# Longer clock-keeping spins, another TensorE order at two pipeline heads, and six row numbers read at once

### What is the reference?

```python
gate_weights = softmax(einsum('bld,de->ble', x, gate_W) + gate_b)
topk_vals, topk_idx = top_k(gate_weights, 2)
boost = x
for i in range(2):                       # the two choices, one after the other
    eo = expert(topk_idx[:, :, i])(boost)    # relu(boost @ W1[e] + b1[e]) @ W2[e] + b2[e]
    outs.append(eo)
    boost = boost + 0.5 * eo             # only after the first
fused = sum(topk_vals[:, :, i:i + 1] * outs[i] for i in range(2))
out = layer_norm(x + fused) ...          # and an outer norm with residual
```

### What does the change do?

SyncE reads the numbers of the first six tiles of the first choice into registers at once, ahead of their loads, where it read one before each load. The spins ahead of the first choice go from 16 to 25. In the first choice the order of TensorE becomes second(s), hidden(s + 2), turn(s + 3), where it was second(s), turn(s + 3), hidden(s + 2), and its head begins turn 0, hidden 0, turn 1, hidden 1, turn 2, second 0 (before: turn 0, turn 1, hidden 0, turn 2, hidden 1, second 0). In the second choice only the head changes: second 0 and second 1 come before turn 3, and turn 2 stands between them. The lists of the other engines stay.

```diff
+    READ_AHEAD = 6
...
             sp.wait_ge(s_eid, 1)
-            for s in range(SLOT_TILES):
+            tile = values(mybir.EngineType.SP, tid[0:1, 0, 0:READ_AHEAD], NO_TILE)
+            for s in range(READ_AHEAD):
+                load_row(0, s, tile[s], rows2[:, s, 2 * C:], s_in2)
+            for s in range(READ_AHEAD, SLOT_TILES):
                 tile = values(mybir.EngineType.SP, tid[0:1, 0, s:s + 1], NO_TILE)
                 load_row(0, s, tile[0], rows2[:, s, 2 * C:], s_in2)
...
-            keep_clock_up(16)
+            keep_clock_up(25)
...
-            tile_pipeline([(0.55, turn), (1.86, hidden), (3.47, lambda s: second(s, first_expert[s]))])
+            tile_pipeline([(-1.8, turn), (-0.9, hidden), (0.5, lambda s: second(s, first_expert[s]))])
             keep_clock_up(28)
-            tile_pipeline([(3.72, lambda s: turn(SLOT_TILES + s)), (5.12, lambda s: hidden(SLOT_TILES + s)),
-                           (6.64, lambda s: second(SLOT_TILES + s, second_expert[s]))])
+
+            def turn2(s):
+                turn(SLOT_TILES + s)
+
+            def hidden2(s):
+                hidden(SLOT_TILES + s)
+
+            def second2(s):
+                second(SLOT_TILES + s, second_expert[s])
+
+            turn2(0)
+            turn2(1)
+            hidden2(0)
+            hidden2(1)
+            second2(0)
+            turn2(2)
+            second2(1)
+            tile_pipeline([(6.72, lambda s: turn2(s + 3), SLOT_TILES - 3),
+                           (7.12, lambda s: hidden2(s + 2), SLOT_TILES - 2),
+                           (8.64, lambda s: second2(s + 2), SLOT_TILES - 2)])
```

### What did one profiled run look like?

How to read it: one execution, slowest core, us unless ns; L and a number is a source line. 1 busy time by engine, 2 the same in 40 slices (tenths; PEclk the granted TensorE clock), 3 DMA queues, 4 the chain that set the end, 5 groups by cost and what they waited for, 6 DMA issues and landing times.

```text
span 163.7 us, 3439 instructions
## 1 busy us (share of the span) xinstructions
PE 134.6 (82%) x773; PEld 91.5 (56%) x778; DVE 128.9 (79%) x529; ACT 94.4 (58%) x325; POOL 96.4 (59%) x115
## 2 busy tenths in 40 slices
PE   0899999897799789384999999999699999998000
PEld 0444554453454665231988888874388878786000
DVE  0676999999999486857489977846559999999950
ACT  3398835674546466130467676630278998998430
POOL 7577236446088776770067777773000878787874
PEclk9999999999858956969699999999999999999955
DMA  4699000020202133432345779710899723132400
GB/s 130 150 345 246 2 2 0 4 64 0 64 19 61 54 102 121 142 96 68 82 136 184 222 240 349 276 47 0 240 364 370 188 25 37 32 42 26 48 20 14
DMA packets 20548, 18.88 MB, mean 115 GB/s; under 512 B 3579, under 2 KB 18884, under 8 KB 20528
## 3 DMA queue, kind: packets, MB, share of 16 engines
q1 hardware_dynamic: 15392, 12.86, 25.9%
q0 software_dynamic: 3840, 5.39, 12.8%
q10 hardware_dynamic: 1296, 0.41, 1.0%
HBM read 9.78 MB, written 10.72 MB: 125 GB/s over the span
## 4 chain that ended last, share of the span: by engine, by line
issue 19%; POOL 16%; DVE 9%; PE 8%; DMA 6%; SPq 1%; ACT 0%; DVEq 0%; POOLq 0%
POOL sorted L589 8%; POOL o L598 4%; DMA rows<-sorted 3%; PE bank L943 3%; DMA sorted<-rows 3%; POOL o L602 3%; PE bank L956 2%; POOL sorted L578 2%; PE bank L935 2%; DVE st L1250 1%; DVE rows L1259 1%; DVE mv L1254 1%; DVE rows L1245 1%; SPq L467 1%; DVE rows L1281 1%
## 5 line engine op out<-in xcount | busy, mean ns | idle before, releaser
L796 PE MATMUL bank<-spin,ones_b 128*128 128x512 bf16 (+1 forms) x101 | 29.6, 444 | 3.8 <-DVE tid L1191 3.2
L589 POOL DMA_INDIRECT sorted<-rows x23 | 22.5, 980 | 16.7 <-DVE rows L1207 9.5
L744 ACT ACTIVATE hT<-bank,w1s 128x128 f32<-128x128 f32 x92 | 28.6, 363 | 5.7 <-PE bank L943 5.6
L956 PE MATMUL bank<-w_all,hT 128*128 x184 | 30.2, 288 | 0.4 <-ACT hT L744 0.4
L943 PE MATMUL bank<-xT,w1s 128*128 128x128 f32 x184 | 29.8, 286 | 0.2 <-ACT xT L737 0.2
L943 PEld LDWEIGHTS bank<-xT,w1s 128*128 128x128 f32 x184 | 26.8, 207 | 1.3 <-ACT xT L737 0.7
L602 POOL DMA_INDIRECT o<-rows x10 | 15.9, 1587 | 16.8 <-ACT rows L764 14.7
L956 PEld LDWEIGHTS bank<-w_all,hT 128*128 128x128 f32 x184 | 24.6, 194 | 1.5 <-issue 0.7
L737 ACT ACTIVATE xT<-bank 128x128 f32<-128x128 f32 x46 | 12.4, 269 | 21.2 <-PE bank L935 21.2
L578 POOL DMA_INDIRECT sorted<-rows x16 | 16.7, 1045 | 9.4 <-DVE rows L1168 5.4
L796 PEld LDWEIGHTS bank<-spin,ones_b 128*128 128x128 bf16 x106 | 12.1, 118 | 17.7 <-issue 10.3
(11 more groups left out here) (150 smaller groups left out, 249.7 us busy)
## 6 DMA issues: line engine op xcount, KB each, us to landing
rows<-sorted SPq DMA_DIRECT2D x23, 196.0 KB, 3.9
sorted<-fill SPq DMA_DIRECT2D x9, 196.0 KB
rows<-sorted SPq DMA_DIRECT2D x23, 68.0 KB, 2.1
xin<-in_L_attn_x SPq DMA_DIRECT2D x4, 256.0 KB, 4.5
w_all<-in_L_ffn_W SPq DMA_DIRECT2D x1, 1024.0 KB, 7.2
o<-rows SPq DMA_DIRECT2D x4, 256.0 KB
sorted<-rows POOLq DMA_INDIRECT x39
o<-rows POOLq DMA_INDIRECT x23
```

Source lines behind the costliest of these rows:

```text
L589: g.indirect_dma_start(sorted2, bass.IndirectOffsetOnAxis(ap=rows2[:, s, at:at + 1].bitcast(I32), axis=0), rows2[:, s, :], None, bounds_ch ...
L744: ins = a.activation(hT[:, n % 3, j * P:(j + 1) * P], psH[n % 2][:, j * P:(j + 1) * P], ACT.Relu, bias=w1s[:, n % SLOT_TILES, H + j:H + j ...
L796: t.matmul(bank[b][:, 0:width], ones_b[:], spin[:, 0:width], start=True, stop=True)
L956: t.matmul(psE[n % 2][:, 0:C], hT[:, n % 3, j * P:(j + 1) * P], w2f[:, bass.ds(e * (HC * C) + j * C, C)], start=(j == 0), stop=False)
```

### What were the times without the change?

| what | value |
|---|---|
| median of 3 runs | 165.37 us (165.17 to 165.6) |
| the profiled execution: its time, its span | 165.5 us, 163.7 us |
| TensorE busy | 134.6 us (82%) |
| VectorE busy | 128.9 us (79%) |
| ScalarE busy | 94.4 us (58%) |
| GpSimd busy | 96.4 us (59%) |
| spins (L796) | 101 matmuls, 29.6 us |
| first transpose of the first choice | at 76.89 us |
| first transpose of the second choice | at 116.12 us |
| a tile of TensorE in the steady row, from second product to second product | 1.31 us (120.30 to 121.61) |

### Faster or slower?

| | before | after |
|---|---|---|
| median | 165.27 us (164.16 to 165.6, 4 runs) | 168.12 us (166.92 to 168.68, 4 runs) |
| the profiled execution: its time, its span | 165.5, 163.7 us | 166.92, 165.1 us |
| TensorE busy | 134.6 us (82%) | 136.9 us (83%) |
| VectorE busy | 128.9 us (79%) | 128.3 us (78%) |
| spins | 101 matmuls, 29.6 us | 110 matmuls, 31.5 us |

The kernel became slower by 1.75%, or 2.85 us between the medians. The profiled execution after is the shortest of its four. Ratios are taken from the undisturbed executions alone, so they can differ from the quotient of the medians; the old first order with the rest of the change has none, because two of its four executions, 169.83 and 311.29 us, were disturbed and only two, 165.65 and 166.11 us, were not.

The account below looks back on a forecast made before the run. TensorE at 1.31 us a tile bounds the first choice; in the second TensorE, then VectorE, then GpSimd's scatters set the pace. 165.37 - 0.8 + 0.75, with some delay perhaps hidden by VectorE, gave 165.2 us, range 164.2 to 166.2.

Parts of the forecast that it names:

- The first head gains 0.8 us: Head of the first choice: nine more spins keep full clock, second product of tile 1 at 81.0 instead of 81.81 us.
- All up to the second choice moves with the head: First choice after its head: TensorE at 1.31 us a tile, so everything up to the second choice shifts by 0.8 us.
- The second head loses 0.75 us: Head of the second choice: ScalarE copies transpose 2 before relu 1; product 2 at 122.4 instead of 121.61, about 0.75 lost.
- VectorE may hide some of it: Second choice: VectorE may hide some of the second head's delay, hence 165.2 us said.
- the way to faster: Second head: the early first product carries VectorE over the gap, 164.4 us; chance of faster 0.37.
- The way to slower: Second head: TensorE's longer wait drops its clock, about 1 us more at half speed, 166.3 us; chance of slower 0.27.

### Why was the prediction wrong?

The forecast was 165.2 us, a range of 164.2 to 166.2, and about no change: 0.8 us gained at the first head and 0.75 us lost at the second. The kernel took 168.12 us, with a ratio of 1.0175 to before. In its profile the first choice ended 0.09 us later instead of 0.8 earlier, and the second head lost 1.30 us.

**Main cause.** The two new orders of TensorE each cost time, and nothing else in the change gives it back. The new order of the first choice alone gave a ratio of 1.0115 (1.0073 to 1.0158; medians 167.2 and 164.85 us): its steady step is 1.354 us instead of 1.310. The new head of the second choice alone gave 1.0125 (1.0046 to 1.0204; 166.81 and 164.85 us): it takes 1.3 us longer, because ScalarE's list was left in its old order. The 25 spins alone gave a ratio of 0.9991 and the six row numbers alone 1.0004, both with intervals of about 0.4% either way.

**The first head gains 0.8 us: so in the profile, but not always.** The second product of tile 1 was forecast at 81.0 us and came at 81.06, at full clock. That it came so close is partly luck: in this execution, as in the trace before, a part of the spins ran at half clock. What failed is the length of the spins, which was added up from one trace: nine more at 0.21 us behind an end at 75.10. In the profiles of three other kernels with 25 spins all of them ran at full clock, took 5.34 us instead of 7.03, and ended about 1.5 us before the first transpose; the clock then fell just as with 16. With the old order the first choice, from its first transpose to its last bias product, takes 31.3 to 31.4 us where the clock holds and 32.7 to 32.8 where it falls; with the new order 32.5 and 33.8 to 35.3. So spins that last to the first transpose, or nearly, went with 1.3 us less, and those that ended early bought nothing; with 25 of them alone the time showed no gain. In this comparison the gain goes with the clock and not with the new order: at full clock the new head took 3.13 us from the first transpose to the first bias product (77.11 to 80.24), the old one 2.90 (76.94 to 79.84), as its first two products each wait 0.37 us for ScalarE's copy, where the old one waits 0.34 us for a row and 0.18 for a relu.

The Trainium skill, "TensorE: Matmul & The Clock Gate", section "HAM oscillation — how this bites in real kernels", tells of an engine that is throttled again while it waits for transfers, so that its next tile starts slow. The trace agrees as to the slow start: with 25 spins alone, behind an idle time of 1.51 us that VectorE's row ended and not a transfer directly, the granted clock was 0.71 in the next stretch.

**All up to the second choice moves with the head: this step failed.** The forecast took the steady step of 1.31 us as given. The new order made it 1.354 us, and from tile 1 to tile 20 that cost 0.84 us, more than the 0.75 us that the head had gained: the last bias product of the first choice came at 109.64 us, against 109.55. With the old order put back and the rest of the change kept, the step was 1.31 again and the first choice 1.12 us shorter (31.41 against 32.53, both at full clock): 0.23 us in the head and 0.89 in the steps behind it. The rows say where the 0.044 us a step sit: before, the transpose ran just ahead of the first product, whose weights began to load 0.16 us before it; now the short bias product runs ahead of it, and load and product begin together. The recorded product grows from 0.61 to 0.71 us, and the transpose behind it shrinks by less. That reading of the step is argued from the rows; no run tried it by itself.

The Trainium skill, "TensorE: Matmul & The Clock Gate", section "Step-by-step: what each phase is for", states that weight loads can be pulled ahead of matmuls in flight, while matmuls stay in order. The trace of before agrees: the load began at 82.51 us, during the transpose of 82.50, and its matmul at 82.67.

**The second head loses 0.75 us: the mechanism was right, the size was not.** ScalarE did keep the copy of transpose 2 ahead of relu 1, and TensorE waited for it. From the last bias product of the first choice to that of tile 2 in the second it took 13.9 us instead of 12.6, so 1.3 us were lost. The forecast left out most of the hand-over from relu to product, 0.14 us each time (118.30 to 118.44, 120.39 to 120.53, 122.76 to 122.90), and 0.09 us for each of the first two products, which start on an idle engine (0.79 us from the product to the next transpose, 118.44 to 119.23, where it was 0.70). Product 2 came at 122.90, not 122.4, of which 0.09 us came in with the first choice. When ScalarE's list was fitted to the new head, relu 1 ahead of the copy, the distance was 12.7 us: the order of ScalarE is the cause of the wait. That kernel still took 167.95 us: the first order stayed in it, and in its profile the clock was at 0.50 from 80 to 84 us, in the first choice, which took 35.34 us.

The Trainium skill, "TensorE: Matmul & The Clock Gate", section "Architectural detail: the array is 16× 32×32, not 1× 128×128", calls ScalarE's queue strict first in, first out. The trace agrees: ScalarE idled 1.30 us for transpose 2 with relu 1 behind it in its list.

**VectorE may hide some of it: it hid nothing.** The first scatter of the output came 1.39 us later (127.87 against 126.48), and the last 1.40 later. So the way to faster, an early first product that carries VectorE over the gap, did not occur either.

**The way to slower, a clock that drops at the second head: it did not occur.** The granted clock was 1.00 in every stretch from 112 to 124 us. The clock did matter, at the first head.

**What stays open.** The profile accounts for 1.4 of the 2.85 us. In that one execution of the changed kernel the clock held, and it was the shortest, 166.92 us; the traces of three other kernels with the new first order, where the clock fell, were 1.3 to 2.8 us longer in the first choice. That the 168 us executions are of that kind is an inference, as they left no trace. Nor do the two losses come off one by one: with the second head's old order put back and the rest kept the ratio was 1.0149, with ScalarE's list fitted 1.0165, neither clear of the 1.0175 of the whole change. And spins and row numbers together came out 1.0% slower (0.2 to 1.8%, four executions), though each alone made no difference. The one profile of that kernel gives no sign that they cost anything: it was 2.63 us late ahead of all that was changed, 2.2 of it within the first 16 us, where six spins of the token-mixing block took 2.77 us instead of 1.46 and began 0.91 us later. Whether its other executions were late in the same way is not known.

### What carries over to other kernels?

When the order of one engine is moved, walk the lists of the engines that serve it in the same order: a list kept in its old order turned an earlier product into a loss of 1.3 us. Price the steady step again after a reorder and multiply it: 0.044 us a tile ate a head's gain of 0.75 us. A number of spins is not a length of time; with part of them at half clock 25 lasted up to 7.03 us, and at full clock 5.34, so what one trace shows them to bridge another execution may not. When two executions differ, look first whether the difference is already there ahead of the changed part, and compare distances that begin and end inside it.

### What had not been expected of the hardware

The same program meets the falls of the clock at other places from one execution to the next. Two profiles of the unchanged kernel had the clock at 0.50 and at 1.00 from 71 to 74 us, and nine of its executions spread from 163.92 to 166.11 us. The same first product was recorded at 0.61 us behind a transpose, with its weight load begun 0.16 us ahead, and at 0.71 us behind the short bias product, with the load beginning together with it; that the load makes the difference is argued, not tried.
